# Experts of layer 0 for the next chunk beside the recurrence of layer 1, with weights in four slots and blocks of 8 pairs

**Profiler page.** The page is one execution under the profiler, slowest core; times in us unless marked ns, Lnnn a source line. Parts: engine busy times, 40 slices in busy tenths (PEclk is TensorE's granted clock), DMA queues, the critical chain, the costliest instruction groups (busy, mean ns, idle before and its releaser), DMA issues.

```text
span 1916.1 us, 21880 instructions
## 1 busy us (share of the span) xinstructions
PE 1242.0 (65%) x7620; PEld 644.2 (34%) x7620; DVE 1116.9 (58%) x3052; ACT 573.6 (30%) x1079; POOL 425.1 (22%) x565
## 2 busy tenths in 40 slices
PE   5999999999999799998120021031010466667887
PEld 2444444344433377776010000010000244453332
DVE  5666665665463122222289999999996344434553
ACT  0455655555455333332110010010000033332222
POOL 2232220000000000000144544534543022211222
PEclk7899999999899799999665565565555577665555
DMA  2000000000000200000403013031100221100000
GB/s 83 13 14 14 15 15 1 14 2 13 2 1 1 99 1 1 1 1 1 93 22 71 0 44 60 0 78 26 40 9 11 43 55 25 22 8 0 1 1 22
DMA packets 58849, 44.38 MB, mean 23 GB/s; under 512 B 8418, under 2 KB 54914, under 8 KB 58002
## 3 DMA queue, kind: packets, MB, share of 16 engines
q1 hardware_dynamic: 58490, 42.58, 9.5%
q10 hardware_dynamic: 248, 0.40, 0.1%
HBM read 28.14 MB, written 10.20 MB: 20 GB/s over the span
## 4 chain that ended last, share of the span: by engine, by line
DVE 29%; PE 23%; issue 5%; DMA 4%; POOL 3%; ACT 1%; SPq 1%; POOLq 0%; DVEq 0%; ACTq 0%
DVE terms L1037 6%; PE st_bank L756 6%; DVE terms L1032 6%; DVE hist L1040 5%; DVE sums L1035 3%; PE smax_bank L746 3%; PE st_bank L746 3%; PE st_bank L1479 3%; DMA q_stack<-scr_q 2%; POOL t L1393 1%; PE st_bank L1450 1%; DVE o_seq L1077 1%; PE smax_bank L1467 1%; DVE inv L895 1%; PE smax_bank L1442 1%
## 5 line engine op out<-in xcount | busy, mean ns | idle before, releaser
L458 PE MATMUL st_bank<-q_t,k_t 32*128 32x512 f32 (+4 forms) x1152 | 352.3, 571 | 7.0 <-ACT probs L626 5.8
L626 ACT ACTIVATE probs<-st_bank 128x512 f32<-128x512 f32 (+3 forms) x576 | 273.4, 526 | 223.4 <-PE st_bank L458 220.1
L438 PE MATMUL smax_bank<-k_t,q_t 32*128 32x512 f32 (+3 forms) x490 | 181.5, 577 | 6.3 <-DMA k_t<-qk_f 5.6
L458 PEld LDWEIGHTS st_bank<-q_t,k_t 32*128 32x128 f32 (+1 forms) x1152 | 120.7, 181 | 180.9 <-ACT probs L626 121.7
L708 PE MATMUL mix_bank<-ident,xn 128*128 128x128 f32 x32 | 9.4, 448 | 215.8 <-DVE xn L534 215.8
L651 POOL TENSOR_SCALAR sdev<-meanvar 128x4 f32<-128x4 f32 x24 | 5.5, 229 | 638.5 <-DVE meanvar L528 638.5
L438 PE MATMUL mix_bank<-k_t,q_t 32*128 32x512 f32 (+3 forms) x270 | 140.9, 603 | 0.0
L478 PE MATMUL pv_bank<-probs,v_aug 128*32 128x512 f32 (+4 forms) x1152 | 135.2, 541 | 2.6 <-ACT heads_T L638 1.8
L438 PE MATMUL st_bank<-k_t,q_t 32*128 32x512 f32 (+3 forms) x264 | 135.7, 595 | 0.1
L819 DVE SCALAR_TENSOR_TENSOR x_sb<-st_bank,gates,x_sb 128x128 f32<-128x128 f32 x128 | 36.0, 345 | 160.0 <-PE st_bank L756 160.0
L756 PEld LDWEIGHTS st_bank<-down,hidden 128*128 128x128 f32 x1024 | 119.9, 194 | 10.5 <-issue 10.5
(11 more groups left out here) (334 smaller groups left out, 2658.0 us busy)
## 6 DMA issues: line engine op xcount, KB each, us to landing
seqs<-scr_seq SPq DMA_DIRECT2D x40, 256.0 KB, 6.7
scr_seq<-dense SPq DMA_DIRECT2D x24, 256.0 KB, 2.3
q_stack<-scr_q SPq DMA_DIRECT2D x24, 128.0 KB
rope<-in_rope SPq DMA_DIRECT2D x2, 1024.0 KB, 5.8
q_t<-qk_f SPq DMA_DIRECT2D x32, 64.0 KB, 2.1
up<-in_up SPq DMA_DIRECT2D x1, 2048.0 KB, 8.3
down<-in_down SPq DMA_DIRECT2D x1, 2048.0 KB, 12.8
scr_q<-parts SPq DMA_DIRECT2D x4, 384.0 KB, 2.5
```

Source lines behind the costliest of these rows:

```text
L438: m = pe.matmul(to[:, 0:w], q_t[at, g, qt * P:(qt + 1) * P], k_t[at, g, 0:w], start=True, stop=True)
L458: pe.matmul(score_banks[u % 3][0:kn, 0:T - q0], k_t[at, g, k0:k0 + kn], q_t[at, g, q0:T], start=True, stop=True).then_inc(a.st, 1)
L626: act.activation(probs[0:kn, q % NPR, k, 0:T - q0], score_banks[u % 3][0:kn, 0:T - q0], ACT.Exp).then_inc(a.ex, 1)
```

**Starting point.**

| | before |
|---|---|
| median of three runs | 1927.48 us (1915.39 to 1935.39) |
| profiled execution, its own time | 1917.93 us |
| its span | 1916.1 us |
| TensorE matmul, busy | 1242.0 us (65%) |
| TensorE weight load, busy | 644.2 us (34%) |
| VectorE, busy | 1116.9 us (58%) |
| ScalarE, busy | 573.6 us (30%) |
| GpSimd, busy | 425.1 us (22%) |
| mean granted TensorE clock, share of full | 0.75 |

**Computes.**

```python
def _L0_ffn_ref(x, router_w, router_b, w1, w2):      # 8 experts, F = 512, top 2 of 9
    probs = softmax(x @ router_w + router_b)
    top_v, top_i = jax.lax.top_k(probs, 2)
    gates = jnp.sum(one_hot(top_i, E + 1) * top_v[..., None], axis=-2)
    h = gelu(jnp.einsum('btd,edf->ebtf', x, w1))
    y = jnp.einsum('ebtf,efd->ebtd', h, w2)
    return jnp.einsum('bte,ebtd->btd', gates[..., :E], y) + gates[..., E:] * x

def _L1_attn_ref(x, ...):
    xx = prev - x                                    # prev: x one token earlier
    proj = lambda mix, W: jnp.einsum('btd,ed->bte', x + xx * mix, W)   # r w k v a b g
    def step(S, ins):                                # S: 8 x 8 per batch and head
        Sa = jnp.einsum('bhvk,bhk->bhv', S, a_t)
        S = S * jnp.exp(w_t)[:, :, None, :] + Sa[..., None] * b_t[:, :, None, :] \
            + v_t[..., None] * k_t[:, :, None, :]
        return S, jnp.einsum('bhvk,bhk->bhv', S, r_t)
    _, o = jax.lax.scan(step, S0, (r, w, k, v, a, b))    # 512 steps, in order
    return jnp.einsum('btd,ed->bte', group_norm(o) * g, W_o) + b_o

x = x + _L0_attn(layernorm(x)); x = x + _L0_xattn(layernorm(x), ctx)
x = x + _L0_ffn(layernorm(x)) ; x = x + _L1_attn(layernorm(x))
x = x + _L1_xattn(layernorm(x), ctx); x = x + _L1_ffn(layernorm(x))
```

**Patch.** The experts of chunk 0 keep their place. The experts of chunk c + 1 are issued among the pairs of recurrence chunk c: adds of experts 3 to 7 early in it, and norm, routing and experts 0 to 2 of chunk c + 2 late in it. Weights go through four slots, the first four loaded at the end of the attention stage, each later one asked for by ScalarE two experts ahead. The up products have two PSUM banks in place of four, and the recurrence's projections three in place of four. A block has 8 pairs in place of 16. The allocation of SBUF is reordered, and some buffers are shared or single. The diff is cut to its core; arguments of `dve_steps` are tokens, two to a pair.

```diff
-HB, PB = 32, 16
+HB, PB = 16, 8
...
-        up0 = sf("up0", [P, E0, F0])
+        up0 = sf("up0", [P, 4, F0])
...
+        up_bank = [st_bank[0][:, 1, :], pv_bank[:, :]]
...
+        def load_expert(eng, g):
+
+            e = g % E0
+            eng.dma_start(up0[:, g % WS, :], io["up0"][:, e, :]).then_inc(weights_in[g % WS], 16)
+            eng.dma_start(down0[:, g % WS, :, :], io["down0"][:, e, :, :]).then_inc(weights_in[g % WS], 16)
 
         def pe_route0(pe, c, part):
             if part == 0:
+                if c == 1:
+                    pe.wait_ge(f.shift, 1)
+                if c >= 2:
+                    pe.wait_ge(r.n2f, per(c - 1, 2, 1))
...
+        def pe_up0(pe, c, e):
+
+            g = per(c, E0, e)
+            pe.wait_ge(ln.xT, f.at(c) + 1)
+            pe.wait_ge(weights_in[g % WS], 32 * (g // WS + 1))
+            for n in range(NF):
+                k = NF * g + n
+                if k >= 2:
+                    pe.wait_ge(f.gelu, k - 1)
+                pe.matmul(up_bank[k % 2], up0[:, g % WS, n * P:(n + 1) * P], x0_T[:, :], start=True, stop=True).then_inc(f.up, 1)
+
+        def pe_down0(pe, c, e):
+
+            g = per(c, E0, e)
+            if g >= 2:
+                pe.wait_ge(f.acc, (g - 1) * B)
+            pe.wait_ge(f.gelu, NF * (g + 1))
+            for b in range(B):
                 for n in range(NF):
+                    m = pe.matmul(y_bank[g % 2][:, b * P:(b + 1) * P], hidden[:, g % 2, n, b * P:(b + 1) * P], down0[:, g % WS, n, :],
+                                  start=(n == 0), stop=(n == NF - 1))
+            m.then_inc(f.down, 1)
 
...
+        def dve_add0(dve, c, e):
+
+            g = per(c, E0, e)
+            if e:
+                dve.wait_ge(f.acc, g * B)
+            dve.wait_ge(f.down, g + 1)
+            for b in range(B):
+                dve.scalar_tensor_tensor(out=x_sb[:, b, c, :], in0=y_bank[g % 2][:, b * P:(b + 1) * P],
+                                         scalar=gates[:, c % 2, b, e:e + 1], in1=x_sb[:, b, c, :],
+                                         op0=ALU.mult, op1=ALU.add).then_inc(f.acc, 1)
 
+        def act_gelu0(act, c, e):
+
+            g = per(c, E0, e)
+            if g >= 2:
+                act.wait_ge(f.down, g - 1)
+                if WS <= g + 2 < E0 * NT:
+                    load_expert(act, g + 2)
+            for n in range(NF):
+                k = NF * g + n
+                act.wait_ge(f.up, k + 1)
+                act.activation(hidden[:, g % 2, n, :], up_bank[k % 2], ACT.Gelu).then_inc(f.gelu, 1)
...
+        def pe_rec_turn(pe, c):
+            pe.wait_ge(f.shift, max(2, c + 1))
+            if c:
+                pe.wait_ge(r.n2f, 2 * c)
+            pe_norm(pe, c, r)
+
         def pe_rec(pe, c):
-            pe_norm(pe, c, r)
             for n in range(7):
                 pe.wait_ge(r.mixed, per(c, 7, n + 1))
-                if n >= 4:
-
-                    pe.wait_ge(r.kept, per(c, 5, n - 3))
-                pe.matmul(ring[n % 4], w1a[:, n, :], xi[:, n % 3, :], start=True, stop=True).then_inc(r.proj, 1)
-                if n in (A_, B_):
-                    pe.wait_ge(r.sq, per(c, 2, n - A_ + 1))
-                    pe.matmul(y_bank[n - A_], blk_ones[:, :], sq[:, n - A_, :], start=True, stop=True).then_inc(r.n2, 1)
+                if n < 3:
+
+                    if c:
+                        pe.wait_ge(r.unit, 2 * c)
+                    if c >= 2:
+                        pe.wait_ge((r.cen, r.sd, r.res)[n], c - 1)
+                else:
+                    pe.wait_ge(r.kept, per(c, 5, n - 2))
+                pe.matmul(ring[n % 3], w1a[:, n, :], xi[:, n % 3, :], start=True, stop=True).then_inc(r.proj, 1)
+            pe.wait_ge(r.sq, per(c, 2, 1))
+            pe.matmul(mix, blk_ones[:, :], sq[:, 0, :], start=True, stop=True).then_inc(r.n2, 1)
+            pe.wait_ge(r.kept, per(c, 5, 5))
+            pe.wait_ge(r.sq, per(c, 2, 2))
+            pe.matmul(ring[0], blk_ones[:, :], sq[:, 1, :], start=True, stop=True).then_inc(r.n2, 1)
 
...
+            load_stage(sp, router_in, router_loads)
+            for g in range(WS):
+                load_expert(sp, g)
...
-            pe.wait_ge(f.load, 16 * len(ffn0_loads))
+            pe.wait_ge(router_in, 16 * len(router_loads))
             for part in range(2):
                 pe_route0(pe, 0, part)
+            pe_up0(pe, 0, 0)
+            pe_up0(pe, 0, 1)
+            for e in range(E0):
+                pe_down0(pe, 0, e)
+                if e + 2 < E0:
+                    pe_up0(pe, 0, e + 2)
+                if e == 5:
+                    pe_route0(pe, 1, 0)
+                if e == 6:
+                    pe_route0(pe, 1, 1)
+                    pe_up0(pe, 1, 0)
+            pe_up0(pe, 1, 1)
+            pe.wait_ge(r.load, 16 * len(rec_loads))
+            pe_rec_turn(pe, 0)
+            pe_down0(pe, 1, 0)
+            pe_up0(pe, 1, 2)
+            pe_rec(pe, 0)
+            for e in (1, 2):
+                pe_down0(pe, 1, e)
+                pe_up0(pe, 1, e + 2)
             for c in range(NT):
-                pe_ffn0(pe, c)
-            pe.wait_ge(r.load, 16 * len(rec_loads))
-            pe_rec(pe, 0)
-            for c in range(NT):
                 if c + 1 < NT:
-                    pe_rec(pe, c + 1)
+                    for e in range(3, E0):
+                        pe_down0(pe, c + 1, e)
+                        if e + 2 < E0:
+                            pe_up0(pe, c + 1, e + 2)
                 if c:
                     pe_out1(pe, c - 1)
+                if c + 1 < NT:
+                    pe_rec_turn(pe, c + 1)
+                    pe_rec(pe, c + 1)
+                if c + 2 < NT:
+                    for part in range(2):
+                        pe_route0(pe, c + 2, part)
+                    pe_up0(pe, c + 2, 0)
+                    pe_up0(pe, c + 2, 1)
+                    for e in range(3):
+                        pe_down0(pe, c + 2, e)
+                        pe_up0(pe, c + 2, e + 2)
...
-                before, after = c > 0, c + 1 < NT
-                dve_steps(dve, c, 0, 6)
+                before, after, second = c > 0, c + 1 < NT, c + 2 < NT
+                dve_steps(dve, c, 0, 4)
                 if after:
+                    dve_add0(dve, c + 1, 3)
+                dve_steps(dve, c, 4, 12)
+                if after:
+                    dve_add0(dve, c + 1, 4)
+                dve_steps(dve, c, 12, 20)
+                if after:
+                    dve_add0(dve, c + 1, 5)
+                dve_steps(dve, c, 20, 28)
+                if after:
+                    dve_add0(dve, c + 1, 6)
+                dve_steps(dve, c, 28, 32)
+                if before:
+                    dve_out1_center(dve, c - 1)
+                dve_steps(dve, c, 32, 36)
+                if after:
+                    dve_add0(dve, c + 1, 7)
+                dve_steps(dve, c, 36, 38)
+                if after:
+                    dve.wait_ge(f.acc, per(c + 2, E0 * B, 0))
                     dve_norm_stats(dve, c + 1, r, chunk(c + 1))
-                dve_steps(dve, c, 6, 16)
+                dve_steps(dve, c, 38, 42)
+                if before:
+                    dve_out1_norm(dve, c - 1)
+                dve_steps(dve, c, 42, 46)
                 if after:
                     dve_norm_apply(dve, c + 1, r, chunk(c + 1))
-                dve_steps(dve, c, 16, 28)
+                dve_steps(dve, c, 46, 52)
+                if before:
+                    dve_out1_residual(dve, c - 1)
+                dve_steps(dve, c, 52, 58)
                 if after:
                     dve_rec_mix(dve, c + 1, range(4))
-                dve_steps(dve, c, 28, 34)
+                dve_steps(dve, c, 58, 64)
                 if after:
                     dve_rec_mix(dve, c + 1, range(4, 7))
-                dve_steps(dve, c, 34, 42)
+                dve_steps(dve, c, 64, 72)
                 if after:
                     dve_rec_norms(dve, c + 1)
-                dve_steps(dve, c, 42, 50)
+                dve_steps(dve, c, 72, 80)
                 if after:
                     dve_rec_units(dve, c + 1)
-                dve_steps(dve, c, 50, 60)
-                if before:
-                    dve_out1_center(dve, c - 1)
-                dve_steps(dve, c, 60, 76)
-                if before:
-                    dve_out1_norm(dve, c - 1)
-                dve_steps(dve, c, 76, 92)
-                if before:
-                    dve_out1_residual(dve, c - 1)
-                dve_steps(dve, c, 92, P)
+                dve_steps(dve, c, 80, 86)
+                if second:
+                    dve_norm_stats(dve, c + 2, f, chunk(c + 2))
+                dve_steps(dve, c, 86, 94)
+                if second:
+                    dve_norm0(dve, c + 2)
+                dve_steps(dve, c, 94, 102)
+                if second:
+                    dve_route0(dve, c + 2)
+                dve_steps(dve, c, 102, 108)
+                if second:
```

(190 more changed lines are left out.)

56 lines of the change are left out of this document (15 added, 41 removed).

**Forecast.** The prediction took layer 0's experts as bound by TensorE and the recurrence by VectorE. It summed 1927 - 177 + 39 + 50 - 5 = 1834 us and forecast 1835 us, range 1790 to 1885 us.

**Outcome.** Faster: a run takes 7.3% less time than it did.

The changed kernel takes 1783.55 us (median of four runs, 1773.84 to 1791.40) against 1921.96 us for the kernel before, beside it (median of four, 1915.39 to 1935.39): a ratio of 0.9269, 95% interval 0.9187 to 0.9351.

The account below looks back on a forecast made before the run.

Parts of the forecast that it names:

- the front: Before the recurrence's pairs: the experts of three chunks, 59 us each on TensorE, leave the front, 177 us less.
- 5 us forecast for early loads: At the front: early weight and router loads save about 5 us.
- 50 us of waiting: VectorE waits 15 to 20 us each for chunks 2 and 3, 15 us for other chunks and longer set-up.
- 7 us per expert: Strongest slower case: clock stays low, VectorE waits 7 us at each of 21 adds; with GpSimd delays, about 2027 us.
- 39 us of added VectorE work: VectorE work TensorE's time used to hide comes back: two chunks at about 16 us, five of eight adds of chunk 1.
- shorter blocks are worth about zero: In the recurrence, shorter blocks double the fixed cost of block work but shorten the tail: about zero.

**Why the prediction was right in direction and too cautious.**

The forecast was 1835 us, 93 us less than before, in a range of 1790 to 1885 us; the kernel took 1783.55 us, 138 us less.

**The main cause of the measured gain** is that TensorE's work for three chunks of experts now runs while VectorE works through the pairs of the recurrence (21 of the 24 experts; three go beside its set-up). With only the experts put back ahead of the recurrence, and all else of the change kept, the stretch from the end of attention to the last residual of the recurrence takes 835.2 us against 708.0 us: 127.2 of the 145.3 us by which the change shortened that stretch (853.3 us before). The shorter blocks bring nearly all of the rest: alone in the kernel before they shortened it by 15.7 us. The two act on each other: with blocks of 16 pairs put back into the changed kernel, the stretch takes 745.0 us, so that the rest of the change brings 108.3 us and the shorter blocks 37.0 us.

**Right: the front.** The prediction took three chunks of 59 us off the front, 177 us. Between the kernel with the experts ahead and the changed one, the time from attention to the first pair falls from 307.9 to 140.2 us, 167.7 us. Of the missing 9 us, 6.8 lie in the set-up of the recurrence, from the last add of the experts ahead of it to the first pair: it takes 56.2 us with the first three experts of chunk 1 in it and 49.4 us without them. The 5 us forecast for early loads were about 2: with the experts ahead and early loads the front took 307.9 us and the whole stretch 835.2 us, in the kernel before with shorter blocks and late loads 309.4 and 837.6 us.

**Wrong: 50 us of waiting.** The step that failed said that TensorE, at half its clock, would keep VectorE waiting 15 to 20 us for the first experts of chunks 2 and 3 each, and 15 us elsewhere. Measured, VectorE's idle time in the pairs rose by 13.7 us (from 36.5 us with the experts ahead to 50.2 us), and with the 9 us missing at the front it is 23 us. The wait for the router's exponential was real, 13.2 us for the two chunks, and is nearly all of that rise. But the adds of the experts waited 0.1 us in all. In chunk 2 TensorE idled for 29 us, then made short products of the norm and the router for 6 us at a granted clock of 0.50, and began the first expert at that clock; its first up product took 1.91 us and its fourth 0.87 us at a granted clock of 1.00. The four took 5.8 us where four at 0.87 us take 3.5, so this cold start cost about 2.3 us and not 7 us per expert.

**Wrong: 39 us of added VectorE work.** This was the time of the routing and of the expert adds that TensorE's time used to hide. VectorE's own lines for experts came to about 44 us in the pairs, but its busy time there rose by only 26.9 us (463.5 to 490.4 us). The adds read their products from PSUM and kept their 0.34 us each while GpSimd ran (72 of the 84 adds in the pairs ran beside one of its operations). And two of VectorE's four operations in a pair, the multiplications that read two tiles from SBUF, got 10.9 us cheaper (215.3 us with the experts ahead, 204.4 us beside them); that fits GpSimd's work going by beside the adds, but it is not shown: no run took the adds away by themselves. The other 6 us are records of neighbouring instructions that overlap.

**Wrong: shorter blocks are worth about zero.** The prediction set twice the fixed cost of the block work against a shorter tail, and counted the operations of a block, not what they do to the other engine. In the stretch of the trace before that is shown below, VectorE's multiplications of two SBUF tiles that start while a GpSimd operation runs end 0.1 to 0.2 us after it, and take 1.0 to 1.2 us where they take 0.27 or 0.32 us alone (the last two rows); the reductions between them, with one input, keep their 0.22 and 0.37 us. The timeline of VectorE and GpSimd before, start and length in us:

```profile
1314.50 1.54 POOL L1008 TENSOR_TENSOR vk<-seq_v,seqs 128x512 f32<-128x512 f32 x1
1314.75 0.22 DVE L1035 TENSOR_REDUCE sums<-terms 128x8 f32<-128x64 f32 x1
1315.00 1.16 DVE L1037 TENSOR_TENSOR terms<-sums,rows_kb 128x64 f32<-128x64 f32 x1
1316.00 1.47 POOL L1011 TENSOR_TENSOR vk<-seq_v,rows_kb 128x512 f32<-128x512 f32 x1
1316.19 0.38 DVE L1040 TENSOR_REDUCE hist<-terms 128x32 f32<-128x128 f32 x1
1316.60 1.05 DVE L1032 TENSOR_TENSOR terms<-hist,by_state 128x96 f32<-128x96 f32 x1
...
1319.38 0.32 DVE L1032 TENSOR_TENSOR terms<-hist,by_state 128x96 f32<-128x96 f32 x1
...
1319.99 0.27 DVE L1037 TENSOR_TENSOR terms<-sums,rows_kb 128x64 f32<-128x64 f32 x1
```

With GpSimd's operations cut in two and nothing else changed, the same multiplications stand at 0.52 and 0.41 us:

```profile
1303.85 1.72 POOL L1022 TENSOR_TENSOR vk<-seq_v,seqs 128x256 f32<-128x256 f32 x2
1304.10 0.22 DVE L1053 TENSOR_REDUCE sums<-terms 128x8 f32<-128x64 f32 x1
1304.36 0.52 DVE L1055 TENSOR_TENSOR terms<-sums,rows_kb 128x64 f32<-128x64 f32 x1
1304.91 0.38 DVE L1058 TENSOR_REDUCE hist<-terms 128x32 f32<-128x128 f32 x1
1305.33 0.41 DVE L1050 TENSOR_TENSOR terms<-hist,by_state 128x96 f32<-128x96 f32 x1
```

The wait lasts to the end of one GpSimd operation, and the reductions pass in its shade: a shorter operation leaves less of a wait behind the same reduction. Cutting the operations alone shortened the pairs from 511.6 to 477.3 us, as much as the two multiplications lost (226.5 to 192.1 us). Over all the pairs, what the multiplications that start during a GpSimd operation take beyond their time alone sums to 77 us before (184 of 512) and to 43 us with the cut (261 of 512), 34 us less: the whole gain. Blocks of 8 halve the operations too, but also add reductions and more of GpSimd's fixed cost (295 us busy in the pairs against 261 us with the cut alone), so they gave 10.8 us in the pairs and 15.7 us in the whole stretch. Beside the experts they were worth more: with blocks of 16 put back into the changed kernel the stretch took 745.0 us, 37.0 us more. Of that 18.1 us are the multiplications, and 13.0 us are waits of the group norm, because longer blocks bring out the last outputs of a chunk later.

The Trainium skill, page "SBUF — State Buffer", section "Who interferes with whom", says that a VectorE instruction with two SBUF inputs contends with a GpSimd instruction that reads SBUF, that the shared ports are locked for a whole instruction, and that a reduction never contends. The trace agrees: 1.16 us against 0.27 us for a multiplication, 0.37 us either way for a reduction.

In sum, with the shorter blocks taken as measured alone: waits 27 us less than forecast, VectorE's work 12 us less, blocks 16 us better, early loads 3 us worse; together 52 us, the distance between the 93 us forecast and the 145 us by which the stretch shrank. Taken the other way, the changed kernel with blocks of 16 gains 108.3 us in the stretch, 15 us more than forecast, and takes 1814.34 us, inside the range. So the term put at zero, the shorter blocks, is what took the result out of the range; the waits and VectorE's work were forecast too high by 39 us in the one order and by about 15 us in the other.

**What to carry to other kernels.**

Where one stage leaves TensorE idle and its neighbour leaves VectorE idle, put them side by side, and price the overlap by what it adds to the busier engine; an add that reads PSUM may cost less there than its own time. When VectorE multiplies two SBUF tiles beside GpSimd, look for durations that end with a GpSimd operation: the length of one GpSimd operation is then a cost on VectorE's chain, and cutting it in two is worth a try before any reordering (here 34 us without any change of order). An engine at half clock that nothing waits for is not a cost.

**What the runs showed of the hardware that was not expected.**

Two half-size operations cost GpSimd more than one: 0.868 us each against 1.525 us for the product of v and k, and yet the kernel gained, since GpSimd had time to spare. The granted clock of TensorE in the attention differed between executions of unchanged work (0.96 and 0.92 over the same 4347 matmuls), which moves the whole time by 20 us, more than the 15.7 us that the shorter blocks alone brought in their stretch. So an effect of that size is read from its stretch of the trace.
